# Attention inputs by a table of steps, ScalarE's roots, weights cast by GpSimd, and the tail's scaling and gate rearranged, in a two-layer transformer kernel

## The edit

The x tiles of attention are made by a table of steps, `next_inputs`: twelve tiles are normalised and transposed before step 0 (eight before), the others one or two steps ahead, and the rows of the next stage (tiles 32 to 39) follow from the same table, with their loads from `xa` four tiles ahead through the ring of x. In attention the reciprocal root is made by ScalarE as Ln, then Exp with scale -0.5, then one small product per tile, where VectorE had three Newton steps. The weights Wv, Wq, Wk are loaded as float32 by SyncE's queue in 24 pieces and cast by GpSimd, where GpSimd's DMA queue cast them on the way. XF, the transposed input of a pass, is laid out as two halves, and the wait for `o_apply` 32 moves behind the first two gate units. In the tail VectorE scales P two slots earlier, and `tail_slots` changes one entry. In pass 4 the gate is made with Tanh, as (tanh(g/2) + 1) * g * up / 2, with one more VectorE instruction for each unit.

```diff
 def XT0(t):
-    return kb(8 * ((t // 4) % 5))
+    return kb((0, 8, 16, 24, 32, 196, 0, 8)[t // 4])
+def RAW(i):
+    i = i % 18
+    return f32(16 + 4 * i if i < 6 else 48 + 4 * i if i < 12 else 80 + 4 * i if i < 16 else 116 + 4 * i)
+def XF(half):
+    return A[:, kb(188 + 8 * half):kb(196 + 8 * half)]
+def next_inputs(n):
+    if 7 <= n <= 14:
+        return ((12,), (13, 14), (15,), (16, 17), (18,), (19, 20), (21,), (22, 23))[n - 7]
+    if 19 <= n <= 28:
+        return (n + 5,)
+    return {29: (34, 35), 30: (36, 37), 31: (38, 39)}.get(n, ())
 def tail_slots(i):
     if i < 14:
-        return (0, 1, 1, 1, 1, 3, 3, 5, 5, 7, 8, 10, 11, 13, 13)[max(i, -1) + 1]
+        return (0, 1, 1, 1, 1, 1, 3, 3, 5, 7, 8, 10, 11, 13, 13)[max(i, -1) + 1]
...
 # TensorE
-    pe.wait_ge(S["wv_in"], 16)
-    for t in range(4):
-        values(t)
+    for dh in range(2):
+        pe.wait_ge(S["w_cast"], 4 * dh + 4)
+        for t in range(4):
+            values(t, (dh,))
...
-    pe.wait_ge(S["wq_in"], 16)
-    pe.wait_ge(S["wk_in"], 16)
+    pe.wait_ge(S["w_cast"], 24)
...
-    queries(0, range(8))
+    x_tile(8)
+    x_tile(9)
+    for i in range(4):
+        queries(0, range(2 * i, 2 * i + 2))
+        if i in (1, 2):
+            x_tile(9 + i)
     for n in range(32):
         if n:
             p_tiles(n - 1)
         scores(n)
-        if 4 <= n < 28:
-            x_tile(n + 4)
-        if n >= 29:
-            x_tile(32 + 2 * (n - 29))
-            x_tile(33 + 2 * (n - 29))
+        for u in next_inputs(n - 1):
+            x_tile(u)
...
 # TensorE, gate_up
+    if k == 2:
+        pe.wait_ge(S["o_apply"], 32)
...
-    if B == 0:
-        pe.wait_ge(S["o_apply"], 32)
 # VectorE, attention: normal() (the Newton root) becomes variances()
+def variances(keys, lo):
+    k = len(keys)
+    o = 3 * (turn[0] % 4)
+    turn[0] += 1
+    settle()
+    step(dv.tensor_scalar(out=VQ[:, o:o + k], in0=VR[:, lo:lo + k], scalar1=1.0, scalar2=None, op0=ALU.mult))
+    dv.tensor_scalar(out=NG[:, o:o + k], in0=..., scalar1=-1.0, scalar2=None, op0=ALU.mult).then_inc(S["vr"], 1)
...
 # VectorE, gate_up
+    scale = DQ
+    if B == TAIL_PASS:
+        step(dv.scalar_tensor_tensor(out=SG(i), in0=SG(i), scalar=1.0, in1=bank(2 * (k % 3)), op0=ALU.add,
+                                     op1=ALU.mult))
+        settle()
+        scale = 0.5 * DQ * DQ
 # VectorE, tail_program
     dv.reduce_max(NM[:, 0:1], PS[:, 6 * 512:8 * 512], ...)
     yield
-    yield
-    yield
     for hf in range(2):
         wait_free(dv, ("TA", bt, hf))
...
     dv.tensor_scalar(out=A[:, PH0:PH0 + 1024], ..., scalar1=LE[:, 0:1], ...).then_inc(S["t_p"], 1)
+    yield
+    yield
     dv.wait_ge(S["t_p"], bt + 1)
 # ScalarE
+def roots(key):
+    vr, dve, o, k = V[key]
+    ac.wait_ge(S["dve"], dve)
+    ac.wait_ge(S["vr"], vr)
+    step(ac.activation(out=RS[:, o:o + k], in_=VQ[:, o:o + k], func=AF.Ln))
+    ac.wait_ge(S["ac"], steps[0])
+    step(ac.activation(out=RS[:, o:o + k], in_=RS[:, o:o + k], func=AF.Exp, scale=-0.5))
+    ac.wait_ge(S["ac"], steps[0])
+    for i in range(o, o + k):
+        step(ac.activation(out=NB[:, i:i + 1], in_=NG[:, i:i + 1], func=AF.Identity, scale=RS[:, i:i + 1]))
+    ac.wait_ge(S["ac"], steps[0])
 # ScalarE, step n of attention
+    queries(g, units[0:2])
     if n:
+        roots(("o", n - 1))
         cnt, rs, nb = R[("o", n - 1)]
-        ac.wait_ge(S["nb"], cnt)
...
+    for u in next_inputs(n):
         normalise(u)
+    queries(g, units[2:8])
 # ScalarE, gate_up
-    ac.activation(out=SG(i), in_=bank(2 * (k % 3)), func=AF.Silu, scale=DQ).then_inc(S["silu"], 1)
+    tanh = B == TAIL_PASS
+    ac.activation(out=SG(i), in_=bank(2 * (k % 3)), func=AF.Tanh if tanh else AF.Silu,
+                  scale=0.5 * DQ if tanh else DQ).then_inc(S["silu"], 1)
 # GpSimd, before step 0
-    for dst, src, sem in ((WV0, wvt0, "wv_in"), (WQ0, wq0, "wq_in"), (WK0, wk0, "wk_in")):
-        po.dma_start(out=A[:, dst:dst + 8192]..., in_=src...).then_inc(S[sem], 16)
+    for i in range(24):
+        po.wait_ge(S["raw_in%d" % i], 16)
+        if i < 8:
+            ...
+            po.tensor_copy(dst[:, :, dh * 512:(dh + 1) * 512], RAW(i)...).then_inc(S["w_cast"], 1)
+        else:
+            dst = (WQ0 if i < 16 else WK0) + (i % 8) * 1024
+            po.tensor_copy(A[:, dst:dst + 1024], RAW(i)).then_inc(S["w_cast"], 1)
...
-    po.wait_ge(S["xst"], 40)
     down_weights(0)
 # SyncE, attention
-    for t in range(9):
+    for t in range(4):
+        x_load(t)
+    for i in range(8):
+        raw_load(i)
+    for t in range(4, 8):
+        x_load(t)
+    for i in range(8, 24):
+        raw_load(i)
+    for t in range(8, 12):
         x_load(t)
     for n in range(3):
         xr_load(n)
+    for t in range(12, 16):
+        x_load(t)
     for n in range(32):
-        if n + 9 < 32:
-            x_load(n + 9)
-        if n == 27:
+        for u in next_inputs(n):
+            if u + 4 < 38:
+                x_load(u + 4)
+        if n == 28:
             for dc in (6, 7):
                 wait_fill(sp, ("G", 7, dc))
-            for f in range(4):
-                xf_load(f)
+            for u in (38, 39):
+                x_load(u)
...
+def raw_load(i):
+    if i >= 18:
+        sp.wait_ge(S["w_cast"], i - 17)
+    ...
+    sp.dma_start(out=RAW(i), in_=(wq0 if i < 16 else wk0)[(i % 8) * 128:(i % 8 + 1) * 128, :]).then_inc(S["raw_in%d" % i], 16)
```

More of the change, by code:

```diff
@@ L87, in build_program @@
         NT = es.enter_context(nc.sbuf_tensor("NT", [128, 16], F32))[:]
+        VQ = es.enter_context(nc.sbuf_tensor("VQ", [128, 12], F32))[:]
+        NG = es.enter_context(nc.sbuf_tensor("NG", [128, 12], F32))[:]
         RS = es.enter_context(nc.sbuf_tensor("RS", [128, 12], F32))[:]
@@ L168, in source @@
         def source(u):
-            if u < 32:
+            if u < 38:
                 return XI(u)
             if u < 40:
-                return f32(96 + 4 * (u % 4))
+                return f32(104 + 4 * (u - 38))
             return XP((u - 40) % 8)
@@ L179, in build_program @@
             + ["wfree0", "wfree1"]
[L180 to L183, removed]
+            + ["ac", "xst", "exp", "o_apply", "silu", "c_w", "c_z", "t_xh", "t_xb", "t_sq", "t_out"]
+            + ["dve", "vr", "nb", "negmax", "pair_free", "t_qn", "t_prod", "t_p"]
+            + ["xadd", "radd", "c_gam", "c_bet", "c_add", "t_w2k", "w_cast"]
+            + ["consts", "cast_gu0", "cast_gu1", "cast_w", "gb_in", "tx_in",
                "tres_st", "cw_in"]
-            + ["x_in%d" % i for i in range(4)] + ["xr_in%d" % i for i in range(4)]
+            + ["x_in%d" % i for i in range(6)] + ["xr_in%d" % i for i in range(4)]
             + ["xa_st%d" % i for i in range(4)]
-            + ["xf_in%d" % i for i in range(4)] + ["gu_in%d" % i for i in range(4)]
+            + ["gu_in%d" % i for i in range(4)]
             + ["wd_in%d" % i for i in range(4)] + ["xp_in%d" % i for i in range(3)]
@@ L190, in build_program @@
             + ["cx_in%d" % i for i in range(2)] + ["xc_st%d" % i for i in range(2)]
-            + ["l1w_in%d" % i for i in range(5)]
+            + ["l1w_in%d" % i for i in range(5)] + ["raw_in%d" % i for i in range(24)]
         )
@@ L199, in build_program @@
         R = {}
+        V = {}
         C_OF = {}
@@ L268, in x_tile, with values @@
                 fill(("X", u), ins)
-            def values(t):
-                for dh in range(2):
+            def values(t, halves=(0, 1)):
+                for dh in halves:
                     b = work(("V", t, dh))
@@ L378, in attention @@
                 p_tiles(31)
-                x_tile(38)
-                x_tile(39)
+                for u in next_inputs(31):
+                    x_tile(u)
                 weighted(31)
@@ L558, in vector_program @@
         def vector_program(dv):
-            seen = [0, 0]
-            count = {"dve": 0, "nb": 0}
+            seen = [0, 0, 0]
+            count = {"dve": 0, "nb": 0, "vr": 0}
             turn = [0]
@@ L619, in normal @@
                     R[key] = (count["nb"], RS[:, o + i:o + i + 1], NB[:, o + i:o + i + 1])
+            def variances(keys, lo):
[4 more added lines that the diff above has]
+                step(dv.tensor_scalar(out=VQ[:, o:o + k], in0=VR[:, lo:lo + k], scalar1=1.0, scalar2=None, op0=ALU.mult))
+                dv.tensor_scalar(out=NG[:, o:o + k],
+                                 in0=MV[:, 2 * lo:2 * (lo + k)].rearrange("p (a b) -> p a b", b=2)[:, :, 0],
+                                 scalar1=-1.0, scalar2=None, op0=ALU.mult).then_inc(S["vr"], 1)
+                count["vr"] += 1
+                V[keys[0]] = (count["vr"], count["dve"], o, k)
+                for i, key in enumerate(keys):
+                    R[key] = (0, RS[:, o + i:o + i + 1], NB[:, o + i:o + i + 1])
             def x_stats(us):
@@ L651, in attention @@
                 dv.wait_ge(S["consts"], 32)
-                for u in range(0, 8, 2):
+                for u in range(0, 12, 2):
```

(86 more changed lines are left out.)

24 lines of the change are left out of this document (7 added, 17 removed).

## The program it belongs to

```python
def ln(x, eps=1e-5):                      # without gain and offset
    m, v = mean(x), var(x)
    return (x - m) / sqrt(v + eps)

def attn0(x):                             # causal, one head of 1024
    q, k, v = x @ Wq.T, x @ Wk.T, x @ Wv.T
    s = where(causal, (q @ k.T) / 32, -inf)
    return softmax(s) @ v

def ffn(x):                               # hidden 3072, weights int / 127
    return (silu(x @ wg.T) * (x @ wu.T)) @ wd.T

def attn1(x):                             # 16 heads of 64, l2-normalised Q, K, Kp;
    # A[s,j,k] = Q[s] . (K_win[j] * Kp_win[k]) / 8 over windows of the last 32 rows;
    # masked so that only the last 32 rows of each sequence see anything
    out = einsum(softmax(A), V_win, V_win) @ W_O + x
    return ln(out) * gamma + beta

x = x + ln(attn0(ln(x)))
x = x + ln(ffn0(ln(x)))
x = x + ln(attn1(ln(x)))
x = x + ln(ffn1(ln(x)))
```

## Where the time went without the edit

| what | before |
|---|---|
| median of 3 runs | 2780.07 us |
| lowest, highest of them | 2776.26, 2934.45 us |
| profiled execution, its own time | 2773.14 us |
| its span on the slowest core | 2771.6 us |
| spans of the 8 cores | 2760.6 to 2771.6 us |
| TensorE busy | 2622.9 us, 95% |
| VectorE busy | 1214.2 us, 44% |
| ScalarE busy | 703.4 us, 25% |
| GpSimd busy | 509.6 us, 18% |
| step n = 0 begins, first gate unit begins | about 111 us, about 660 us |
| one matmul 128x512, the group of the gate/up line, mean | 380 ns (pipelined; two overlap) |

### Profiler output for the unedited kernel

The page is one execution under the profiler, slowest core; times in us unless marked ns, Lnnn a source line. Parts: engine busy times, 40 slices in busy tenths (PEclk is TensorE's granted clock), DMA queues, the critical chain, the costliest instruction groups (busy, mean ns, idle before and its releaser), DMA issues.

```text
span 2771.6 us, 39727 instructions; the slowest of 8 cores (2760.6 to 2771.6 us)
## 1 busy us (share of the span) xinstructions
PE 2622.9 (95%) x13280; PEld 1226.5 (44%) x13280; DVE 1214.2 (44%) x3575; ACT 703.4 (25%) x942; POOL 509.6 (18%) x252
## 2 busy tenths in 40 slices
PE   5879988977999999999999999999999999999998
PEld 2434434433444444444444444444444444444443
DVE  3144444443125555554555554334554453252123
ACT  2333233322112222122222222443122222121110
POOL 0021112101001341243134220220232122011002
PEclk9999999998999999999999999999999999999999
DMA  9299799976533344345334535823244332332212
GB/s 197 38 186 177 129 163 178 160 136 146 134 126 121 114 137 152 107 142 157 113 114 137 168 110 175 172 80 108 95 139 131 120 115 100 130 114 76 77 69 77
DMA packets 111946, 354.79 MB, mean 128 GB/s; under 512 B 9888, under 2 KB 9888, under 8 KB 111744
## 3 DMA queue, kind: packets, MB, share of 16 engines
q1 hardware_dynamic: 84480, 297.71, 32.8%
q0 software_dynamic: 27264, 54.53, 16.0%
HBM read 339.35 MB, written 103.02 MB: 160 GB/s over the span
## 4 chain that ended last, share of the span: by engine, by line
PE 83%; DVE 7%; issue 4%; DMA 3%; ACT 2%; POOL 2%; DVEq 0%; SPq 0%; another core or an unknown queue 0%; ACTq 0%; POOLq 0%
PE PS L397 43%; PE PS L417 24%; PE PS L333 3%; PE PS L288 3%; PE PS L309 3%; PE PS L276 2%; PE PS L266 2%; DMA A<-xa 1%; DVE BNS L576 1%; DVE BNS L579 1%; PE PS L354 1%; ACT A L869 1%; DMA A<-x_in 1%; PE PS L446 1%; POOL A L1101 1%
## 5 line engine op out<-in xcount | busy, mean ns | idle before, releaser
L397 PE MATMUL PS<-A 128*128 128x512 bf16 x6144 | 1336.9, 380 | 10.1 <-ACT A L915 6.1
L397 PEld LDWEIGHTS PS<-A 128*128 128x128 bf16 x6144 | 598.9, 98 | 735.3 <-issue 23.8
L417 PE MATMUL PS<-A 128*128 128x512 bf16 x3072 | 672.4, 379 | 0.0
L699 DVE SCALAR_TENSOR_TENSOR A<-PS,A 128x512 bf16<-128x512 f32 x384 | 263.0, 691 | 606.9 <-PE PS L397 480.4
L417 PEld LDWEIGHTS PS<-A 128*128 128x128 bf16 x3072 | 298.4, 98 | 351.1 <-issue 0.4
L940 ACT ACTIVATE A<-PS 128x512 f32<-128x512 f32 x384 | 220.9, 592 | 613.6 <-PE PS L397 597.4
L1116 POOL TENSOR_TENSOR A<-A 128x1024 f32<-128x1024 f32 x64 | 150.2, 2347 | 1192.5 <-DVE A L751 1192.5
L873 ACT ACTIVATE A<-PS 128x512 bf16<-128x512 f32 (+5 forms) x246 | 176.4, 728 | 580.4 <-PE PS L266 284.3
L576 DVE BATCH_NORM_STATS2 BNS<-A 128x6 f32<-128x512 f32 x160 | 110.1, 688 | 159.2 <-POOL A L1103 95.6
L1081 POOL TENSOR_TENSOR A<-A 128x1024 f32<-128x1024 f32 x32 | 75.1, 2348 | 565.5 <-ACT A L915 565.5
L869 ACT ACTIVATE A<-A,NB,RS 128x1024 bf16<-128x1024 f32 x96 | 118.0, 1236 | 170.0 <-DVE NB L613 169.9
(11 more groups left out here) (97 smaller groups left out, 1412.1 us busy)
## 6 DMA issues: line engine op xcount, KB each, us to landing
A<-s_gu SPq DMA_DIRECT2D x192, 512.0 KB, 3.7
A<-x_in SPq DMA_DIRECT2D x64, 512.0 KB, 17.4
A<-xa SPq DMA_DIRECT2D x64, 512.0 KB, 6.7
A<-xc SPq DMA_DIRECT2D x64, 512.0 KB, 5.2
s_gu<-gu POOLq DMA_DIRECT2D x24, 1024.0 KB, 38.6
xa<-A SPq DMA_DIRECT2D x32, 512.0 KB, 13.0
xb<-A SPq DMA_DIRECT2D x32, 512.0 KB, 2.6
A<-xb SPq DMA_DIRECT2D x32, 512.0 KB, 4.9
```

Of the source, the lines that this page charges most:

```text
L397: ins = pe.matmul(bank(2 * (k % 3) + sel), A[:, w + cc * 128:w + (cc + 1) * 128], A[:, XF0 + cc * 1024 + half * 512: XF0 + cc * 1024 + (ha ...
L417: ins = pe.matmul(bank(2 * (k % 3) + dh), A[:, H0 + hc * 1024 + dj * 128: H0 + hc * 1024 + (dj + 1) * 128], A[:, WD0 + hc * 1024 + dh * 51 ...
L699: dv.scalar_tensor_tensor(out=A[:, H0 + hc * 1024 + half * 512: H0 + hc * 1024 + (half + 1) * 512], in0=bank(2 * (k % 3) + 1), scalar=DQ, ...
```

## Timing with the edit

Run time went down by 2.7%.

The changed kernel takes 2704.74 us (median of 4 runs, 2701.28 to 2706.83), the kernel before 2779.34 us beside it. The ratio is 0.9734, 95% interval 0.9715 to 0.9753: 74 us or 2.7% faster. In the experiments a time is given as such a ratio, which leaves disturbed runs out, and not as a median.

A forecast was written before the change was run, and what follows sets the result against it. TensorE was taken to set the pace whenever it isn't waiting, so its idle time counted. 14 + 10 + 22 + 6 + 4 + 9 = 65 us off 2780 gave 2715 us, 8 in 10 between 2682 and 2760.

The forecast's parts named there:

- 2 to 3 us come off each waiting step: Attention's short steps: three small ScalarE instructions make the root in 1.5 to 2 us, where VectorE's took about 4 us.
- the two stretches of short steps: Attention, 110 to 180 us and 380 to 460 us: 14 us and 10 us saved.
- the first stretch: Attention from 110 to 180 us, TensorE busy 50.4 of 70 us: 14 us saved.
- tiles made ahead: Attention's first steps: twelve tiles ready ahead also take the transposes out of them; no size of its own.
- the three stretches: Attention at 110 to 180, 380 to 460 and 580 to 660 us: savings of 14, 10 and 22 us.
- The long steps: Attention's long steps between the stretches of short ones: 6 us saved.
- The re-read and the first gate units: Third stretch, 580 to 660 us: xa re-read issued four tiles ahead and first gate units released, 22 us saved.
- The prologue: Before attention: TensorE's work can't start much earlier, same weights read and GpSimd must cast them; 4 us saved.
- The tail: 1790 to 1900 us: P scaled two slots earlier and ScalarE's table loads gone, 9 us; VectorE's added instruction fits idle time.
- The rival that did not come: Attention: ScalarE reloads tables between logarithm and exponential each step, 100 us, of which 85 would show: 2800 us.
- the last stretch: Attention's third stretch, 580 to 660 us: 22 us from the earlier xa re-read and the released first gate units.

## Looking back

### Why the prediction was right in size and wrong about the root

**The main cause.** The changed kernel is faster (0.9734, about 74 us) because waits of TensorE in attention's short and last steps went (49.3 us up to the first gate matmul), and because the tail's scaling of P now comes before TensorE asks for it (17.0 of the 18.9 us gained where the tail runs). With all shared parts of attention undone step by step, the first gate matmul moved from 609.6 us to 619.8 (root and order of ScalarE's evacuations), 634.9 (and the table of steps), 643.9 (and the late re-read) and 658.9 us (the kernel before): 10.2 + 15.1 + 9.0 + 15.0 = 49.3 us. The 15.0 us are the weights' casts and loads (3.8), the later wait of the first gate units (6.3) and the last steps (4.9). The terms of this ladder depend on its order, since the parts replace one another, and none is finer than some microseconds: three executions with the same attention reached the first gate matmul at 602.6, 606.5 and 609.6 us. The stretch from the apply of tile 0 to that of tile 8 repeated to 0.1 us. It took 92.4 us in the changed kernel, 93.2 with the root alone undone, 96.9 with the order alone, 100.8 with the table alone, 108.1 with root and order, 115.4 with all three, and 116.1 us before.

**"2 to 3 us come off each waiting step", by the root.** This is the step that failed: in a waiting step the apply was to start 2 to 3 us earlier because ScalarE's three small instructions replace VectorE's Newton root. It gave the root most of 24 us in the two stretches of short steps. With VectorE's Newton root put back alone, the first gate matmul came 0.3 us later, the first down matmul of pass 0 3.5 us later, and the kernel's ratio was 0.9750 against 0.9734 with overlapping intervals. The prediction had read VectorE's chain (about 6 us from the statistics to the hand-over) and taken it for the step's only path. It also misread it: in the step at 434 us VectorE's root and product run from 436.5 to 439.4 us, 2.9 us and not 4, and 440.64 is the start of the normalisation of x behind the apply:

```profile
436.48 0.17 DVE NY L591
439.22 0.17 DVE NB L613
439.53 0.04 ACT A L915
440.64 1.24 ACT A L869
```

A second path ended only 1.1 us ahead of the apply: ScalarE waits for the V matmuls and evacuates two banks. What the root could give in such a step was that 1.1 us, and the root's own instructions on ScalarE took 1.2 us. The lag from the weighted sum to the apply stayed at 5.2 to 5.3 us in most steps. In the first three steps, where two query evacuations stand ahead of the apply, it was 5.0 to 5.1 us (4.6 to 6.6 before); with those behind the apply and the root on ScalarE it was 3.5 us.

**The saving in the short steps was there all the same.** Predicted were 14 us in the first stretch and 10 in the second; measured were 23.2 us between the applies of tiles 0 and 5, and 12.4 us between those of tiles 15 and 23. The reason was given only in half a sentence: tiles made ahead. Root and evacuation order together are worth 10.2 us where each alone gives 0.3 and 1.7, and the table on top of them 15.1 us where alone it gives 5.3. In the kernel before, between 110 and 198 us, TensorE stood 12.2 us for an evacuated query bank that was queued behind the apply and 7.1 us for a normalised tile. The first wait was 0.4 us with the root alone undone, 5.7 us with the order alone, 9.3 us with both, and only with both and the table undone did the two waits return as 12.2 and 7.1 us.

**The clock.** The prediction read the granted clock (0.88, 0.91 and 0.82 in the three stretches) but had no term for it. Where the waits went, the level rose: 258 matmuls in the first stretch were busy 50.4 us at 0.88, and as many (not all the same ones) 45.7 us at 1.00. From the start to 700 us, the time at the lower level fell from 64.9 to 23.9 us, and it came back with the waits (30.7, 44.4 and 58.0 us with root and order, the table, and the late re-read undone). This is a part of each term of the ladder, not one beside them, and it is one reason why the terms came out larger than their waits.

**The long steps.** Predicted were 6 us saved; measured were 6.2 us given back between the applies of tiles 5 and 15. The table makes two tiles in step 9, where VectorE waits 7.2 us for their loads; that step took 20.7 us and 14.2 us with the old table.

**The re-read and the first gate units.** Predicted were 22 us; the steps from tile 23's apply to the first gate matmul gained 18.1 us. Putting the re-read back alone cost 12.7 us (step 27 38.6 us against 27.9), and the gate's later wait is worth 6.3 us. The load still stands in the chain with 23.35 us, so it is hidden only in part.

**The prologue.** Predicted 4 us; the weights' part is 3.8 us at the first apply in the comparison in which all else is equal. GpSimd's cast took 1.04 us for each of 24 pieces and kept pace with the loads. The changed kernel shows only 1.8 us of it at the first apply (118.9 us), since the four more tiles made ahead take up to 3.1 us (115.8 us without them). That point varied by 1.7 us between executions with the same attention.

**The tail.** Predicted 9 us, measured 18.9 us between the first gate and the first down matmul of pass 4 (239.5 us before, 220.6 us after): the right mechanism, mis-sized, and with a false share. With the scaling back in its late slot, that stretch took 237.6 us; with Silu back and the slot kept, 220.5 us. TensorE's idle time for the scaled P is 15.6 us before, 1.8 us after and 16.3 us with the late slot, so the row of that one group had most of the size. The prediction took the idle time of a 110 us window, while the eight rounds stretch beyond it: 9.9 of the 15.6 us lie in the window. The other 1.9 us of the gain go with a wait that the prediction did not name: for a weight of the tail, loaded by DMA, TensorE stood 0.7 to 4.3 us on every core before and at most 1.7 us on four cores after. Taking out the sixteen table loads (20.6 us) together with adding VectorE's instruction changed 0.1 us, and TensorE waited for neither, so the loads' share in the 9 us was false and the instruction fitted in, as forecast.

**The rival that did not come.** The forecast feared a table load between logarithm and exponential in each step. The changed kernel has one load at the first logarithm in all of attention, and one at the first exponential of the tail. The Trainium skill, "ScalarE: Activation LUTs", section "Table sets: the hidden batching unit", says that one set holds both the logarithm and the exponential, and that the hyperbolic tangent comes with the exponential. The trace agrees: 1 load of 1.28 us for 38 pairs of Ln and Exp, and no reload for 48 Tanh beside 16 Exp, where 48 Silu beside 16 Exp had 16.

**Luck in the sum.** Forecast were 65 us, measured about 74 us, of which the fixed points of the profiles show 69.5. That the two are near is in part luck: the short steps gave 11.6 us more than forecast and the tail 9.9 more, the long steps 12.2 less, the last stretch 3.9 less and the prologue 2.2 less.

**What stays open.** How the 4.9 us of the last steps divide, and why the tail waits less for its weight.

### What to carry to other kernels

Before an operation on a latency chain is made shorter, look at what else the consuming engine does just ahead of it: two evacuations that ended 1.1 us ahead of the apply left the faster root nothing to give, and only an experiment that undoes two parts together shows what substitutes are worth. First measure what the same code varies by, and read small parts from a stretch that repeats. A wait's row in the costliest groups (who waits, for whom, in total) gave 15.6 us for a slot worth 17.0, where the busy share of a window had led to 9. Where short steps leave TensorE idle, waits cost more than their length, since the granted clock falls with them (258 matmuls were busy 50.4 us at 0.88, and as many 45.7 us at 1.00).

### What the runs showed of the hardware

Idle gaps of some microseconds in attention went with a granted clock at the lower level: up to 700 us the median core spent 64.9 us at it with the waits of before, 58.0, 44.4 and 30.7 us as they were removed, 23.9 us in the changed kernel. A small ScalarE instruction on 128x2 elements took 0.20 us and the next began 0.29 us after it, and Ln, Exp and one product take 0.97 to 1.03 us until the apply; VectorE's Newton root and product, twelve instructions, took 2.9 us. GpSimd cast 128x1024 float32 to bf16 in 1.04 us.
